# Audio tower with attention and experts: three kinds of small instructions are put elsewhere in their queues

## The chip, the cores and the metric
One core of a Trainium2 chip runs the kernel. The metric is device time in microseconds of one execution, the median of three runs.

## The reference, cut to what matters
Per batch row b (64 of them, 250 time steps, 32 channels in, width 128):
```python
x_diff = differences of x in time
x_emb = x_diff @ W_ve.T + b_ve
h = 0.5 * (ewma(x_emb) + flip(ewma(flip(x_emb)))) @ W_lin.T + b_lin      # two scans, alpha 0.1
n = layernorm(h)
q, k, v = n @ w_qkv.T                                                    # 8 heads of 16
a = softmax(q @ k.T / 4 + bias)                                          # bias falls with distance, one side
h = h + (a @ v) @ w_out.T + b_out
n2 = layernorm(h)
g = top-2 of 8 gates, from n2 pooled over time                           # one choice per batch row
h = h + sum over the 2 experts of g * gelu(gelu(n2 @ w1 + b1) @ w2 + b2)
```

## The kernel before, in words
**Two stages.** In the first, "steps" i = -3 to 63 run a pipeline over the 64 batch rows (`run_pipeline`, L143): step i exponentiates the scores of row i, takes the maxima of row i+2 (head 7 of row i+1), makes q and k of row i+3, and ends rows i-1 and i-2 (projection, second norm, router). In the second (`run_rows`, L1561), the two chosen experts of each row are computed: numbered places n, one for every `hidden` (first product of an expert, GELU, split into two bf16 parts) and every `output` (second product), and after each place a `tail(n)` in which the last two rows (`end[0]` = 62, `end[1]` = 63) finish their first stage. `finish` turns a row's output to tokens and adds h.

**Order by hand.** Every engine has its own in-order queue and its own `iteration(i)`, a loop over heads h = 0 to 7 with ifs that say where each piece of work stands. Engines meet by semaphores only, with counts worked out from the row. `done`, `old`, `nxt`, `mid`, `new`, `here`, `ahead`, `scan` are rows i-2, i-1, i+1, i+2, i+3, i+5, i+6, i+7.

**What each does around the change.** TensorE: per head a pair of `scores_t` (L1289 and L1294) and a pair of `scores` (L1262) into one of two banks each; `scores` of a head waits until VectorE has reduced the head two before it. VectorE: `score_max` (L878) reduces 125 x 500 scores from PSUM to two maxima per head; `max_parts` (L886, L888) splits the 16 maxima of a row into two bf16 parts, SBUF to SBUF; TensorE's `turn_max` (L1280) transposes them, ScalarE copies them out (L669) and SP writes them as two more rows of the stack (L387). `norm2_stats` (L892), `norm2_aggregate` (L896, L898, L899) give mean and variance of row i-2; GpSimd's `deviation` (L540, L542) makes the rstd of them by pow; ScalarE's `normed` (L638) applies it, TensorE's `turn_norm2` (L1214) turns it, `norm2_hi` (L685, ScalarE) and `norm2_low` (L903, VectorE) split it, `router` (L1364) multiplies it and `router_out` (L926, VectorE) copies that out.

**Groups of four rows.** The first norm is computed from products of the inputs for four rows at once, one piece in each step: in step i with i mod 4 = 1, VectorE's two scans (L776, L782) and GpSimd's sum (L516); in i mod 4 = 2 TensorE's `spread_product` (L1197), VectorE's L791, TensorE's `variance` (L1202), VectorE's `variance_out` (L798), GpSimd's `deviation_of_inputs` (L524, pow), ScalarE's L611, TensorE's `turn_rstd`, VectorE's `normed_inputs` (L806) and ScalarE's `normed_high` (L617); in i mod 4 = 3 GpSimd's `normed_low` (L528: xh - high part, 128 x 500, two SBUF inputs) and `parts_of_x` (L534, L536: 128 x 250 each), then SP's DMAs that lay them out by row (L415 to L419, and L428 two steps later). `turn_max` of the step i mod 4 = 2 also waits for the variance's copy, since both use the bank `ps_in`:
```python
                if begins_group(ahead):
                    pe.wait_ge(s_ve1, ahead.group + 1)
```
In steps 1 to 4 of every eight GpSimd also splits a piece of an expert's weights (L548, L550).

**The tail of before:** on TensorE row 63's norm is turned at n = 6 and its router is at n = 8, and the turn waits for the router of row 62 to have been copied out of the bank they share:
```python
                if row.index == B - 1:
                    pe.wait_ge(s_sgo, row.plus(-1).count())
                pe.wait_ge(s_xn2, row.count(NT))
```
The first places n on every engine are hidden(0, 0), hidden(0, 1), hidden(1, 0), output(0, 0), hidden(1, 1), output(0, 1) [n = 5], hidden(2, 0), output(1, 0) and finish(0) [n = 7], hidden(2, 1), output(1, 1), hidden(3, 0), output(2, 0) and finish(1) [n = 11], hidden(3, 1), output(2, 1) [n = 13], hidden(4, 0) [n = 14].

Of the kernel before, what the change touches and what calls it, by code (L numbers as in the profile page):

```python
# [153 lines left out]
def begins_group(row):  # L154

    return row.exists and row.u % U == 0


def phases(nc, h_rows, ws, fills, biases, xt_all, sg_all, identf, attn_b_col, gate_b_row, consts, consts16,
# [7 lines left out]
    with ExitStack() as ctx:  # L167
# [331 lines left out]
        def _(pool):  # L499
# [4 lines left out]
            def differences(group):  # L504
                pool.wait_ge(s_x, group * 16 + 16)
                if group > 0:
                    pool.wait_ge(s_smooth, group * 2)
                pool.tensor_tensor(x_diff[:, 1:T], x_raw[:, 1:T], x_raw[:, 0:T - 1], ALU.subtract).then_inc(s_diff, 1)
# [17 lines left out]
            def normed_low(group):  # L526
                pool.wait_ge(s_xqh, group + 1)
                pool.tensor_tensor(xq[:, 1, :, :], xh[:], xq[:, 0, :, :], ALU.subtract).then_inc(s_xql, 1)  # L528

            def parts_of_x(group):  # L530
                pool.wait_ge(s_smooth, group * 2 + 1)
                if group > 0:
                    pool.wait_ge(s_xer[(group - 1) % 2], 48 * ((group - 1) // 2 + 1))
                pool.tensor_tensor(xe[:, 0, :], xs[:, 0, :], zero[:].broadcast_to([D, T]), ALU.add).then_inc(s_xe, 1)  # L534
                pool.wait_ge(s_xe, group * 2 + 1)
                pool.tensor_tensor(xe[:, 1, :], xs[:, 0, :], xe[:, 0, :], ALU.subtract).then_inc(s_xe, 1)  # L536

            def deviation(row):
                pool.wait_ge(s_ve2, row.count(2))
                pool.tensor_tensor(rs2[0:P, 0, :], ve2[0:P, 0, :], power[0:P, 0:NT], ALU.pow).then_inc(s_rp2, 1)  # L540
                pool.wait_ge(s_rp2, row.count())
                pool.tensor_tensor(rs2[0:P, 1, :], ve2[0:P, 1, :], rs2[0:P, 0, :], ALU.mult).then_inc(s_rs2, 1)  # L542
# [23 lines left out]
            pool.memset(e_wide[:], math.e).then_inc(s_const_e, 1)  # L566

            def iteration(i):
                scan, ahead, here, done = (i.plus(k) for k in (7, 6, 5, -2))
                if begins_group(here) and here.group > 0:  # L570
                    normed_low(here.group)
                    parts_of_x(here.group)
                if begins_group(scan) and scan.group > 0:
                    differences(scan.group)
                if done.exists:
                    deviation(done)
                if begins_group(ahead) and ahead.group > 0:
                    deviation_of_inputs(ahead.group)
                if begins_group(scan) and scan.group > 0:
                    both_averages(scan.group)  # L580
                if i.exists and 1 <= i.u <= 4:
                    split_piece(i.first // L, i.u - 1)
# [4 lines left out]
            n = BATCHES[1][1]  # L587
# [6 lines left out]
        def _(act):  # L594
# [147 lines left out]
            def tail(n):  # L742
                if n == 0:
                    normed(end[0])
                if n == 1:
                    o_turned_out(end[1])
                    norm2_hi(end[0])
                    h2_out(end[1])
                if n == 4:
                    normed(end[1])  # L750
                if n == 6:
                    norm2_hi(end[1])

            run_pipeline(iteration)
# [5 lines left out]
        def _(dve):  # L760
# [25 lines left out]
            def spread_terms(group):  # L786

                dve.wait_ge(s_gx, group + 1)
                if group > 0:
                    dve.wait_ge(s_var, group)  # L790
                dve.scalar_tensor_tensor(y_q[:], ps_in[:, 0:T], spread_g[:, 0:1], xs[:, 0, :], ALU.add,  # L791
                                         ALU.mult).then_inc(s_y, 1)

            def variance_out(group):
                dve.wait_ge(s_var, group + 1)
                if group > 0:
                    dve.wait_ge(s_rp1, group)
                dve.tensor_scalar(ve1[0:P, :], ps_in[0:P, 2 * D:2 * D + NT * U], spread_0[0:P, 0:1], None,  # L798
                                  ALU.add).then_inc(s_ve1, 1)
# [105 lines left out]
            def norm2_low(row):  # L905
                low(row, xt_all[:, row.index, 1, :], norm2_bank(row), xt_all[:, row.index, 0, :], s_x2h, s_x2l)
# [22 lines left out]
            def iteration(i):  # L929
                scan, ahead, new, mid, nxt, old, done = (i.plus(k) for k in (7, 6, 3, 2, 1, -1, -2))  # L930
                scans = begins_group(scan) and scan.group > 0
                begins = begins_group(ahead) and ahead.group > 0
                for h in range(NH):
                    row, g = (nxt, NH - 1) if h == 0 else (mid, h - 1)
                    if row.exists:
                        score_max(row, g)
                    if h == 0 and nxt.exists:
                        max_parts(nxt)
                    if h == 0 and done.exists:
                        norm2_stats(done)  # L940
                    if h == 0 and begins:
                        spread_terms(ahead.group)
                    if h == 1 and done.exists:
                        norm2_aggregate(done)
                    if h == 1 and new.exists:
                        low(new, parts[:, 0:4:3, :], ps_qk[:, 0:2 * T].rearrange("p (a t) -> p a t", a=2),
                            parts[:, 1:3, :], s_qkh, s_qkl)
                    if h == 1 and begins:
                        variance_out(ahead.group)
                    if h == 2 and scans:  # L950
                        ends(scan.group)
                    if h == 3 and scans:
                        average_forward(scan.group)
                    if h == 4 and old.exists:
                        o_normed(old)
                    if h == 4 and scans:
                        average_backward(scan.group)
                    if h == 5 and done.exists:
                        norm2_low(done)
                    if h == 6 and begins:  # L960
                        normed_inputs(ahead.group)
                    if h == 7 and done.exists:
                        router_out(done)
                    at = i.index, h
                    if at == (ROUTE, 6):
                        token_scores(0)
                    if at == (ROUTE + 1, 2):
                        token_weights(0)
                    if at == (ROUTE + 1, 6):
                        token_columns(0)  # L970
                    if at == (ROUTE + 2, 6):
                        pooled_logits(0)
                    if at == (ROUTE + 3, 2):
                        logits(0)
                    if at == (ROUTE + 3, 6):
                        gates(0)
                    if at == (ROUTE + 3, 7):
                        best(0)
                    if at == (ROUTE + 4, 2):
                        best_sum(0)  # L980
                    if at == (ROUTE + 4, 5):
                        choices(0)
                    if at == (ROUTE + 4, 6):
                        choice_weights(0)
                    if at == (ROUTE + 5, 6):
                        choice_columns(0)
                    if at == (ROUTE + 6, 6):
                        choice_biases(0)
# [142 lines left out]
            def tail(n):  # L1131
                if n == 0:
                    norm2_low(end[0])
                if n == 1:
                    norm2_stats(end[1])
                if n == 2:
                    norm2_aggregate(end[1])
                if n == 5:
                    router_out(end[0])
                if n == 7:  # L1140
                    norm2_low(end[1])
                if n == 9:
                    router_out(end[1])

            def route(b):
# [32 lines left out]
        def _(pe):  # L1178
# [361 lines left out]
            def tail(n):  # L1540
                if n == 0:
                    weigh(end[1], 1)
                if n == 1:
                    turn_to_tokens(end[1])
                if n == 2:
                    turn_o(end[1])
                    turn_norm2(end[0])
                if n == 3:
                    project(end[1])
                if n == 5:  # L1550
                    router(end[0])
                if n == 6:
                    turn_norm2(end[1])
                if n == 8:
                    router(end[1])

            run_pipeline(iteration)
# [83 lines left out]
```

## Time and profile before
| what | value |
|---|---|
| median of the runs (range) | 1051.59 us (1050.63 to 1052.87) |
| the profiled execution's own time | 1052.19 us |
| its span, first to last instruction | 1050.4 us |
| TensorE matmul busy | 996.8 us, 95% |
| VectorE busy | 872.3 us, 83% |
| ScalarE busy | 748.3 us, 71% |
| GpSimd busy | 232.1 us, 22% |
| mean granted TensorE clock | 0.996 |

The first stage fills the span up to about 675 us, the experts the rest. PE is TensorE, DVE VectorE, ACT ScalarE, POOL GpSimd. L12 is line 12 of the kernel before. In a timeline the columns are start in us, duration in us, engine, line, operation, output<-input and shapes, count, and in brackets how long the engine had been idle and what ended that. Merged instructions give one duration for all. Ends of matmuls are modelled, and an instruction may start before the recorded end of the one ahead of it on its engine.

### The profile page before, as it was taken

How to read it: one execution, taken by the hardware profiler on the slowest of the kernel's cores; microseconds unless marked ns; L12 is line 12 of the kernel's file. 1: busy time of each engine (PE TensorE's matmuls, PEld its weight loads, DVE VectorE, ACT ScalarE, POOL GpSimd, SP SyncE). 2: the span in 40 equal slices, each digit the busy share in tenths (PEclk: the TensorE clock that was granted, in tenths of full speed). 3: DMA queues.
4: the chain of work that ended last, by engine and by line, in shares of the span. 5: the costliest groups of instructions: out<-in, count | busy, mean ns of one | idle time of the engine just before them, and what ended most of it. 6: DMA issues, size and time to landing. Idle time of an engine off the chain costs nothing.

```text
span 1050.4 us, 28545 instructions
## 1 busy us (share of the span) xinstructions
PE 996.8 (95%) x9600; PEld 812.3 (77%) x9600; DVE 872.3 (83%) x2014; ACT 748.3 (71%) x1837; POOL 232.1 (22%) x326
## 2 busy tenths in 40 slices
PE   3799999999999999999999999989999999999997
PEld 2577777777777777777777777768888888888886
DVE  6788888888888888888888888468888988888886
ACT  2267777777777777777777777857777767777775
POOL 4222232232232232232232211105900000000000
PEclk9999999999999999999999999989999999999999
DMA  2312322322322322322322221101111111111111
GB/s 52 95 49 81 86 57 79 85 59 81 84 59 80 84 59 79 86 59 80 85 60 79 81 59 46 37 24 43 50 50 45 47 47 47 49 50 48 46 48 41
DMA packets 115002, 64.97 MB, mean 62 GB/s; under 512 B 74637, under 2 KB 113813, under 8 KB 114865
## 3 DMA queue, kind: packets, MB, share of 16 engines
q1 hardware_dynamic: 114145, 62.94, 22.1%
q8 instruction: 86, 1.41, 0.6%
q10 hardware_dynamic: 720, 0.20, 0.1%
q14 instruction: 51, 0.42, 0.1%
HBM read 15.36 MB, written 16.38 MB: 30 GB/s over the span
## 4 chain that ended last, share of the span: by engine, by line
PE 71%; DVE 23%; issue 3%; DMA 1%; ACT 1%; SPq 1%; POOL 0%; DVEq 0%; ACTq 0%
DVE mx L878 10%; PE ps_s L1262 8%; PE ps_qk L1510 8%; PE ps_in L1510 8%; PE ps_s L1494 8%; PE ps_st L1494 7%; PE ps_st L1289 7%; PE ps_o L1310 6%; PE ps_st L1294 3%; PE ps_tail L1340 3%; DVE parts L903 3%; PE ps_tail L1323 3%; PE ps_tail L1521 2%; PE ps_qk L1214 2%; DVE st L892 2%
## 5 line engine op out<-in xcount | busy, mean ns | idle before, releaser
L878 DVE TENSOR_REDUCE mx<-ps_s 125x2 f32<-125x500 f32 x512 | 333.6, 671 | 83.0 <-PE ps_s L1262 81.3
L662 ACT ACTIVATE pt<-ps_st 125x500 f32<-125x500 f32 x512 | 296.5, 596 | 94.7 <-PE ps_st L1294 92.6
L1262 PE MATMUL ps_s<-stacks 96*125 96x250 bf16 x1024 | 201.2, 279 | 14.2 <-DVE mx L878 11.7
L1289 PE MATMUL ps_st<-stacks 100*125 100x250 bf16 x1024 | 203.2, 280 | 1.0 <-ACT pt L662 0.4
L1109 DVE TENSOR_TENSOR stacks<-stacks 128x1000 bf16<-128x1000 f32 x128 | 154.0, 1203 | 4.4
L1262 PEld LDWEIGHTS ps_s<-stacks 96*125 96x125 bf16 x1024 | 124.8, 140 | 32.6 <-DVE mx L878 30.1
L1294 PE MATMUL ps_st<-bf_consts 125*125 125x250 bf16 x512 | 140.5, 274 | 0.0
L1289 PEld LDWEIGHTS ps_st<-stacks 100*125 100x125 bf16 x1024 | 115.8, 137 | 31.2 <-ACT pt L662 21.5
L1310 PE MATMUL ps_o<-pt,v_sb 125*17 125x250 f32 x2048 | 134.0, 379 | 0.0
L732 ACT ACTIVATE stacks<-ps_st,b_sel 128x250 f32<-128x250 f32 x256 | 99.1, 472 | 38.5 <-PE ps_st L1494 38.5
L1107 DVE CAST stacks<-stacks 128x1000 bf16<-128x1000 f32 x128 | 87.0, 680 | 47.4 <-PE ps_qk L1510 25.8
L540 POOL TENSOR_TENSOR rs<-ve,power 125x2 f32<-125x2 f32 x64 | 45.1, 705 | 333.9 <-DVE ve L899 333.9
L732 ACT ACTIVATE stacks<-ps_s,b_sel 128x250 f32<-128x250 f32 x256 | 99.0, 470 | 17.8 <-PE ps_s L1494 16.2
L1510 PE MATMUL ps_in<-stacks,ws 128*128 128x250 bf16 x768 | 93.9, 272 | 0.6 <-DVE stacks L1109 0.6
L1494 PE MATMUL ps_st<-xt_all,ws 128*128 128x250 bf16 x768 | 93.4, 270 | 0.0
L1494 PE MATMUL ps_s<-xt_all,ws 128*128 128x250 bf16 x768 | 92.9, 269 | 0.2 <-ACT stacks L732 0.2
L1510 PE MATMUL ps_qk<-stacks,ws 128*128 128x250 bf16 x768 | 92.7, 269 | 0.0
L1510 PEld LDWEIGHTS ps_in<-stacks,ws 128*128 x768 | 75.0, 98 | 9.3 <-issue 0.9
L1494 PEld LDWEIGHTS ps_st<-xt_all,ws 128*128 x768 | 74.9, 98 | 8.0 <-issue 0.4
L1494 PEld LDWEIGHTS ps_s<-xt_all,ws 128*128 x768 | 74.0, 97 | 8.5 <-issue 0.6
L1510 PEld LDWEIGHTS ps_qk<-stacks,ws 128*128 x768 | 74.5, 97 | 7.8
L1310 PEld LDWEIGHTS ps_o<-pt,v_sb 125*17 125x17 f32 x2048 | 47.3, 97 | 43.0 <-issue 9.1
(209 smaller groups left out, 1570.7 us busy)
## 6 DMA issues: line engine op xcount, KB each, us to landing
stacks<-parts SPq DMA_DIRECT2D x384, 62.5 KB, 2.6
h_rows<-h_all SPq DMA_DIRECT2D x64, 125.0 KB
stacks<-h_rows SPq DMA_DIRECT2D x64, 125.0 KB
out_h<-stacks SPq DMA_DIRECT2D x64, 125.0 KB
wf<-in_w SPq DMA_DIRECT2D x16, 256.0 KB, 3.4
xq_rows<-xq SPq DMA_DIRECT2D x48, 62.5 KB
xe_rows<-xe SPq DMA_DIRECT2D x48, 62.5 KB, 2.4
x_raw<-in_x SPq DMA_DIRECT2D x16, 125.0 KB, 3.5
```

Of the source, the lines that this page charges most:

```text
L540: pool.tensor_tensor(rs2[0:P, 0, :], ve2[0:P, 0, :], power[0:P, 0:NT], ALU.pow).then_inc(s_rp2, 1)
L662: act.activation(pt[0:P, h, :, :].rearrange("p a t -> p (a t)"), ps_st[h % 2][0:P, 0:NT * T], ACT.Exp, scale=LAMBDA).then_inc(s_exp, 1)
L732: last = act.activation(hid[:, k, c, :], ps_h[2 * k + half][:, j * T:(j + 1) * T], ACT.Gelu, bias=b1_sel[:, c, k, b:b + 1])
L878: dve.tensor_reduce(mx[0:P, h * NT:(h + 1) * NT], ps_s[h % 2][0:P, 0:NT * T].rearrange("p (a t) -> p a t", a=NT), AX_X, ALU.max).then_inc( ...
L1107: dve.tensor_copy(hid_h[:, k, :, :], hid[:, k, :, :]).then_inc(s_hh, 1)
L1109: dve.tensor_tensor(hid_l[:, k, :, :], hid[:, k, :, :], hid_h[:, k, :, :], ALU.subtract).then_inc(s_hl, 1)
L1262: last = pe.matmul(ps_s[h % 2][0:P, t * T:(t + 1) * T], head(0, row, h, ROWS_MAX, t * P, P), head(1, row, h, ROWS_MAX, 0, T), start=True, ...
L1289: pe.matmul(ps_st[h % 2][0:P, t * T:(t + 1) * T], head(1, row, h, ROWS_ALL, t * P, P), head(0, row, h, ROWS_ALL, 0, T), start=(t == 0), st ...
L1294: pe.matmul(blocks, identb[0:P, 0:P], diag[0:P, :, :], start=False, stop=True, skip_group_check=True).then_inc(s_st, 1)
L1310: last = pe.matmul(ps_o[CG * j:CG * j + VW, 0:T], v_sb[0:P, row.slot, k, HG * g + j, :], pt[0:P, HG * g + j, k, :], start=(k == 0), stop=( ...
L1494: last = pe.matmul(dst, ws[:, e[s], wp, c * D:(c + 1) * D], xt_all[:, b, xp, :], start=(n == 0), stop=(n == 2))
L1510: last = pe.matmul(ps_e[k][:, 0:T], ws[:, e[s], wp, HID + c * D:HID + (c + 1) * D], part[:, k, c, :], start=(c == 0 and n == 0), stop=(c = ...
```

## The change
On VectorE `variance_out` goes ahead of `norm2_aggregate` and `low` in its step. On GpSimd `normed_low` waits until VectorE has made the low part of the next row's maxima, and `parts_of_x` comes behind the rstd of row i-2. In the tail, norm, turn, splits and router of row 63 come at later places n.
```diff
@@ GpSimd, iteration
                 if begins_group(here) and here.group > 0:
+                    if nxt.exists:
+                        pool.wait_ge(s_ml, nxt.count())
                     normed_low(here.group)
-                    parts_of_x(here.group)
                 if begins_group(scan) and scan.group > 0:
                     differences(scan.group)
                 if done.exists:
                     deviation(done)
+                if begins_group(here) and here.group > 0:
+                    parts_of_x(here.group)
@@ ScalarE, tail
-                if n == 4:
+                if n == 8:
                     normed(end[1])
-                if n == 6:
+                if n == 10:
                     norm2_hi(end[1])
@@ VectorE, iteration
+                    if h == 1 and begins:
+                        variance_out(ahead.group)
                     if h == 1 and done.exists:
                         norm2_aggregate(done)
                     if h == 1 and new.exists:
                         low(new, parts[:, 0:4:3, :], ps_qk[:, 0:2 * T].rearrange("p (a t) -> p a t", a=2),
                             parts[:, 1:3, :], s_qkh, s_qkl)
-                    if h == 1 and begins:
-                        variance_out(ahead.group)
@@ VectorE, tail
-                if n == 2:
+                if n == 3:
                     norm2_aggregate(end[1])
-                if n == 5:
+                if n == 6:
                     router_out(end[0])
-                if n == 7:
+                if n == 11:
                     norm2_low(end[1])
-                if n == 9:
+                if n == 14:
                     router_out(end[1])
@@ TensorE, tail
-                if n == 6:
+                if n == 10:
                     turn_norm2(end[1])
-                if n == 8:
+                if n == 13:
                     router(end[1])
```

## Rows read from the trace of the kernel before
**Rows 1.** Windows, steps 3 and 0: us; busy (count) by engine; PEclk, DMA share, GB/s
```profile
352.16:362.02 9.86, 9.22 (x100) 7.33 (x99) 8.61 (x22) 7.92 (x20) 3.26 (x5) 1.00 0.22 58
362.02:371.31 9.29, 9.22 (x101) 7.33 (x99) 7.70 (x22) 7.29 (x19) 1.49 (x3) 1.00 0.34 93
```
**Rows 2.** Timeline of DVE in step 3
```profile
353.64 0.39 DVE L886 CAST mxp<-mx 125x16 bf16<-125x16 f32 x1
354.07 0.53 DVE L888 TENSOR_TENSOR mxp<-mx,mxp 125x16 bf16<-125x16 f32 x1
...
356.50 1.87 DVE L878 TENSOR_REDUCE mx<-ps_s 125x2 f32<-125x500 f32 x3
```
**Rows 3.** Timeline of DVE in step 0
```profile
363.50 0.17 DVE L886 CAST mxp<-mx 125x16 bf16<-125x16 f32 x1
363.71 0.17 DVE L888 TENSOR_TENSOR mxp<-mx,mxp 125x16 bf16<-125x16 f32 x1
...
364.78 0.24 DVE L896 BATCH_NORM_AGGREGATE mv<-st 125x2 f32<-125x6 f32 x2
365.05 0.17 DVE L898 TENSOR_SCALAR ve<-mv 125x2 f32<-125x2 f32 x1
...
365.79 1.87 DVE L878 TENSOR_REDUCE mx<-ps_s 125x2 f32<-125x500 f32 x3
```
**Rows 4.** Timeline of POOL in step 3
```profile
352.87 1.14 POOL L528 TENSOR_TENSOR xq<-xh,xq 128x500 bf16<-128x500 f32 x1 [5.17 <-ACT xq L617]
353.96 0.61 POOL L534 TENSOR_TENSOR xe<-xs,zero 128x250 bf16<-128x250 f32 x1
```
**Rows 5.** Timeline of PE in step 3, the fourth scores
```profile
357.22 0.43 PE L1262 MATMUL ps_s<-stacks 96*125 96x250 bf16 x2 [0.64 <-DVE mx L878]
```
**Rows 6.** Waits from 60 to 660 us: total us, times, longest
```profile
PE ps_in L1280 <- DVE ve L798: 5.5, 14, 0.4
```
**Rows 7.** Timeline of PE in step 2
```profile
344.21 0.60 PE L1202 MATMUL ps_in<-own,y_q 128*125 128x4 f32 x4
...
345.91 0.21 PE L1280 MATMUL ps_in<-bf_consts,mxp 125*32 125x125 bf16 x1 [0.40 <-DVE ve L798]
...
346.97 0.38 PE L1262 MATMUL ps_s<-stacks 96*125 96x250 bf16 x2
```
**Rows 8.** Timeline of DVE in step 2
```profile
345.55 0.22 DVE L798 TENSOR_SCALAR ve<-ps_in,spread 125x8 f32<-125x8 f32 x1
345.68 0.67 DVE L878 TENSOR_REDUCE mx<-ps_s 125x2 f32<-125x500 f32 x1
```
**Rows 9.** Timeline of PE among the first experts
```profile
687.15 1.45 PE L1494 MATMUL ps_s<-xt_all,ws 128*128 128x250 bf16 x12
692.71 0.68 PE L1214 MATMUL ps_o<-identf,xn 125*128 125x125 f32 x2 [4.11 <-DVE sg_all L926]
693.18 2.71 PE L1510 MATMUL ps_in<-stacks,ws 128*128 128x250 bf16 x12
...
696.11 1.99 PE L1494 MATMUL ps_st<-xt_all,ws 128*128 128x250 bf16 x12
698.65 0.19 PE L1364 MATMUL ps_o<-wrh,xt_all 128*125 128x9 bf16 x1 [0.55 <-DVE xt_all L903]
```
**Rows 10.** Timeline of DVE among the first experts
```profile
689.53 1.20 DVE L1109 TENSOR_TENSOR stacks<-stacks 128x1000 bf16<-128x1000 f32 x1
692.09 0.48 DVE L1121 SCALAR_TENSOR_TENSOR stacks<-stacks,weight_bc 128x250 f32<-128x250 f32 x1 [1.35 <-ACT stacks L740]
```
**Rows 11.** Window among the first experts, columns as in rows 1 (0.57 is PEclk)
```profile
692.70:698.00 5.30, 5.29 (x28) 4.02 (x28) 1.97 (x3) 2.01 (x7) 0.00 (x0) 0.57 0.00 0
```
**Rows 12.** The chain that ended last: start, us, what
```profile
700.44 1.29 PE ps_s L1494 x12
```
**Rows 13.** Timeline of PE in the ramp
```profile
35.91 0.68 PE L1214 MATMUL ps_in<-identf,rs_wide 125*128 125x125 f32 x2 [0.33 <-ACT rs_wide L611]
```
**Rows 14.** The page's groups: busy us, mean ns, idle before, releasers
```profile
L1289 PE MATMUL ps_st<-stacks 100*125 100x250 bf16 x1024 | 203.2, 280 | 1.0 <-ACT pt L662 0.4 <-DMA stacks<-mxt 0.3
```

More of the change, by code:

```diff
@@ L568, in iteration @@
             def iteration(i):
-                scan, ahead, here, done = (i.plus(k) for k in (7, 6, 5, -2))
+                scan, ahead, here, nxt, done = (i.plus(k) for k in (7, 6, 5, 1, -2))
                 if begins_group(here) and here.group > 0:
+                    if nxt.exists:
+                        pool.wait_ge(s_ml, nxt.count())
                     normed_low(here.group)
-                    parts_of_x(here.group)
                 if begins_group(scan) and scan.group > 0:
```

## The prediction
> **What bounds the kernel now.** I read, in this order, the page's busy shares (the table above), the waits summed over the audio rows, the same four consecutive steps cut out by windows, and the timelines of VectorE, GpSimd and TensorE inside these steps. A "step" is one pass of the pipeline, i; its place in a group of four is i mod 4. TensorE is busy almost throughout, so a step lasts as long as its matmuls plus the few places where TensorE waits. Steps 3 and 0 of a group give TensorE the same work, 9.22 us busy in both, and yet step 3 lasts 9.86 us and step 0 9.29 us [rows 1]. The 0.57 us between them are idle TensorE, and the reader is to find them on VectorE. In step 3 its two small instructions on the maxima, L886 and L888, take 0.39 and 0.53 us [rows 2]; in step 0 they take 0.17 each [rows 3]. GpSimd runs L528 and L534 just then [rows 4], and L886 ends where L528 ends, L888 where L534 ends. Everything behind them on VectorE is late: the reduction of head 1 starts 4.34 us into step 3 (356.50 - 352.16) [rows 1, 2], but 3.77 us into step 0 (365.79 - 362.02) [rows 1, 3], and TensorE's fourth scores start 0.72 us behind it [rows 2, 5]. In step 2 TensorE waits in another place: L1280, the turn of the maxima, waits for the variance's copy L798, 0.40 us, 14 times [rows 6, 7].
>
> **Variance copied first.** Nothing is added; L798 goes ahead of the two aggregates, their two scalars and the low part L903, and carries its wait for TensorE's product L1202 with it. The five instructions from L896 to L903 take 1.01 us (364.78 to 365.79 in step 0 [rows 3]), so that without them VectorE would come to L798 at 345.55 - 1.01 = 344.54 [rows 8], but the product ends at 344.21 + 0.60 = 344.81 [rows 7], so with a few hundredths for the semaphore it starts at 344.85. A wait of 0.31 us is added. Behind it on VectorE's queue stand the aggregate (GpSimd's rstd and ScalarE's norm hang on it, and the norm isn't reached before the turned maxima are out), L903 (SP's last two stack DMAs, behind four that still issue) and then the reduction of head 1, which starts at 345.68 + 0.31 = 345.99 [rows 8]. TensorE's L1280 finds its value at 345.07 and need not wait, which alone would give 0.46 us (the 0.40 and the restart). But the fourth scores need head 1's maximum: 345.99 + 0.72 = 346.71, against 346.97 now [rows 7]. That is 0.26 us, less 0.04 for a restart behind a wait: 0.22 us, 14 times: **3.1 us**. Ends: nothing, if the product comes 0.2 us later than its modelled end, and 14 x 0.46 = 6.4 us, if VectorE didn't have to wait. I take the middle, since the product's end is a row.
>
> **Low part behind the maxima.** L528 moves to the end of L888 and adds a wait on GpSimd; queued behind it are the rstd of the row two back and then the parts of x. In step 0, where the maxima are undisturbed, L888 ends 1.86 us into the step (363.71 + 0.17 - 362.02) [rows 1, 3]. L528 would run from about 1.94 to 3.08 with its 1.14 us [rows 4]. The rstd needs L899, the twin behind L898, which starts at 3.03 [rows 3]: later than that, so it isn't delayed. L534 and its fellow come after it, under reductions that read PSUM, and a reduction keeps its 0.67 us whatever GpSimd does. Its readers on SP: the low part's DMA comes behind SP's stack DMAs, and the group is first used two steps (some 19 us [rows 1]) later, so 1.1 us of lateness is hidden, and so are the parts of x and the expert weights' split behind them. VectorE gets back 0.22 + 0.36 = 0.58 us [rows 2, 3], TensorE the 0.57 us between the steps, in 14 full groups: **8.0 us**. What VectorE does under L528 now: the statistics, a PSUM reduction, the aggregates at 2.76 and L898 at 3.03 [rows 1, 3]. Did the port stay taken until 3.08, L898 would lose 0.05 us, and an aggregate that needs it up to 0.32. From rows 2 and 4, L886 would have done its usual 0.17 us from 353.86 on, 0.15 before L528's recorded end, so I take the port as free at 2.93, ahead of L898, and cost it at nothing. Bounds: 14 x 0.57 = 8.0 and 14 x (0.57 - 0.32) = 3.5 us.
> The Trainium skill, page "SBUF — State Buffer", section "SBUF: two separate sides", says that a GpSimd instruction and a VectorE one with two SBUF inputs or in a two-port mode exclude each other for a whole instruction; the ends in rows 2 and 4 agree. By the same rule L898, an fp32 SBUF scalar operation, stands in the way of L528's new place: the sum would be 0.7 us smaller.
>
> **Last row's norm and router.** Same instructions, other places; no DMA is moved, SP's queue holds only the spills and the outputs. Now TensorE stops 4.11 us ahead of L1214 for the router's copy L926, which is queued on VectorE behind L1121, which waits for ScalarE's expert output, itself behind a norm that waits for GpSimd [rows 9, 10]. Then its clock is down: the granted clock is 0.57 of full from 692.7 to 698.0 [rows 11], 1.2 GHz for most of it. Twelve matmuls take 2.71 and 1.99 us [rows 9] in place of 1.45: 1.80 us, and some 0.3 in the two turns, 2.1 in all. The router then waits 0.55 us for L903 [rows 9]. Sum 4.11 + 2.1 + 0.55 = 6.8, with small restarts 7.0. What is late next: the turn of row 0's output. Two blocks of 1.29 us [rows 12] from 687.15 [rows 9] bring TensorE there at 689.73. It needs L1121, and VectorE's order up to L1109 at 689.53 doesn't change (the aggregate only trades places with a scaling), so L1121 follows at 690.65 and ends with its 0.48 us at 691.13 [rows 10]. TensorE waits 1.4 us. The new places of turn, low part and router then come with 0.2 us or more to spare by the same counting. 7.0 - 1.4 = **5.6 us**. Bounds: 7.0, if the wait is hidden, and 3.5, if 1.4 us of idleness lower the clock again. The nearest rows are the 4.11 us that did and the 0.40 to 0.55 us that didn't; 1.4 is nearer to the short ones.
>
> **The ramp.** TensorE waits 0.33 us for the first group's rstd [rows 13], which hangs on L798, now earlier; and L886 is disturbed there too. 0.3 us, between 0 and 0.5.
>
> **Sum.** 3.1 + 8.0 + 5.6 + 0.3 = 17.0 us off the profiled execution's 1052.19 (span 1050.4) gives 1035.2, span 1033.4. That execution is 0.6 us above the median of 1051.59, so the forecast is **1034.6**.
>
> **Rivals.**
> *The whole wait is won* (0.12): the product is there when VectorE comes, and L1280's 0.46 us go entirely; 3.3 more, 1031.3. Against it: the product's modelled end.
> *The port is met again* (0.13): an aggregate or L898 is blocked under L528, 0.16 us per group (the aggregate until 2.93): 2.2 us less, 1036.8; with 0.32, 1039.1. The rule cited above is of this kind, at 0.05 us per group, 1035.3. For it: GpSimd's span there is new. Against: L898 starts behind the inferred release.
> *The clock falls in the new wait* (0.08): 2.1 us less, 1036.7.
> *The third step's gain is given back* (0.09): SP issues the maxima's DMA at an unchanged time, for its queue is full of input rows in step 3; TensorE, 0.57 us earlier, waits at L1289 in step 1. Or the port wasn't the cause of the long L886 and L888, and then the move does nothing. Either way 8.0 less, 1042.6. Against: the page has 0.3 us of such waits in 1024 instructions [rows 14], and L886 and L888 end with GpSimd's.
> *Slower* (0.03): VectorE's new wait. With W for it, head 1's reduction and so the fourth scores come W later, and each group gains 0.53 - W. At W = 0.53 the first part is worth nothing, at 1.7 us it has eaten all the others (13.9 us over 14 groups is 0.99, and 0.15 for what a measurement can tell). W = 1.9 gives 1034.6 + 14 x 1.59 = 1056.9. Nothing shows a product 1.6 us behind its modelled end.
> The forecast itself has 0.52, and 0.03 is for gains that cancel.
>
> **How the numbers follow.** The cases from 1031.3 to 1039.1 hold 0.85, and their bounds combine to 1030 below and 1041 above; that is the range, and the 1042.6 and the slower case stay out. A measurement of this kernel can tell about 0.2%, 2.1 us, from no change. All but the last rival and the cancelling lie far beyond that: faster 0.94, same 0.03, slower 0.03.
>
> **What would show it.** Windows of step 3 at 9.29 us and of step 2 about 0.22 us shorter; L886 and L888 at 0.17 us in every step but perhaps the first; L528 beginning behind L888; L896 and L898 unchanged (else the port rival); no wait of L1280 for L798, and in its place 0.2 us ahead of the fourth scores in step 2, with a VectorE wait of 0.3 us ahead of L798. In the experts: one wait of 1.4 us ahead of L1521 in place of 4.11, granted clock 1.00 throughout. A step 3 above 9.6 us, or more than a wait or two for the maxima's DMA, would prove the second part wrong; a dip of the clock near 690 us the third.

## The result, and the profile after

The changed kernel takes **1035.09 us** (four runs, 1033.88 to 1035.33), the kernel before, run beside it, 1051.57 us (1050.63 to 1052.87): ratio 0.984, 95% interval 0.9823 to 0.9857, faster by 16.5 us (1.6%). The forecast was 1034.6. The profiled execution took 1034.9 us with a span of 1033.1. In the kernel after, the lines of VectorE, TensorE and ScalarE near the change stand four higher than before (L1266 is the `scores` that was L1262, L802 the variance's copy that was L798). In e5 and e8 they stand two higher than before, in e6 three and in e7 six; what a row does is told by its operation and tiles.

First the windows of steps 2 and 3 of one group and of step 0 behind them, columns as in [rows 1]:
```profile
335.22:345.78 10.56, 10.51 (x109) 8.30 (x107) 8.58 (x25) 7.51 (x19) 2.49 (x3) 1.00 0.36 98
345.78:355.07 9.29, 9.22 (x101) 7.33 (x99) 8.04 (x22) 7.82 (x20) 3.25 (x5) 1.00 0.24 63
355.07:364.35 9.28, 9.21 (x100) 7.32 (x99) 7.69 (x22) 7.29 (x19) 1.50 (x3) 1.00 0.34 93
```
Step 3 now lasts as long as step 0; in [rows 1] it was 0.57 us longer. Step 2 is 10.56 us; it ran from 341.40 to 352.16 before, 10.76.

**Step 3.** The timeline of VectorE in it, beside [rows 2, 3]:
```profile
347.26 0.17 DVE L890 CAST mxp<-mx 125x16 bf16<-125x16 f32 x1
347.47 0.18 DVE L892 TENSOR_TENSOR mxp<-mx,mxp 125x16 bf16<-125x16 f32 x1
347.56 0.48 DVE L896 BATCH_NORM_STATS2 st<-h_all 125x6 f32<-125x128 f32 x2
...
348.54 0.24 DVE L900 BATCH_NORM_AGGREGATE mv<-st 125x2 f32<-125x6 f32 x2
348.81 0.17 DVE L902 TENSOR_SCALAR ve<-mv 125x2 f32<-125x2 f32 x1
```
The timeline of GpSimd in the same step, beside [rows 4]:
```profile
347.73 1.14 POOL L528 TENSOR_TENSOR xq<-xh,xq 128x500 bf16<-128x500 f32 x1 [5.75 <-DVE mxp L892]
349.12 0.70 POOL L540 TENSOR_TENSOR rs<-ve,power 125x2 f32<-125x2 f32 x1 [0.26 <-DVE ve L903]
```
The two parts of the maxima take 0.17 and 0.18 us where they took 0.39 and 0.53. L528 waits for them and is still over 0.26 us before the rstd can begin. L528 is recorded from 347.73 to 348.87: the second of the two statistics and the aggregates lie under it, L902 only with its first 0.06 us, and all keep their times.

**Step 2.** The timeline of VectorE, beside [rows 8]:
```profile
337.77 0.67 DVE L882 TENSOR_REDUCE mx<-ps_s 125x2 f32<-125x500 f32 x1
338.67 0.23 DVE L802 TENSOR_SCALAR ve<-ps_in,spread 125x8 f32<-125x8 f32 x1 [0.23 <-PE ps_in L1206]
338.81 0.24 DVE L900 BATCH_NORM_AGGREGATE mv<-st 125x2 f32<-125x6 f32 x2
...
339.82 1.87 DVE L882 TENSOR_REDUCE mx<-ps_s 125x2 f32<-125x500 f32 x3
```
VectorE waits for TensorE's product. Head 0's reduction begins at 337.77 and head 1's at 339.82, 2.05 us apart; in [rows 8] and the row ahead of it (343.96 and 345.68) it was 1.72. The wait costs VectorE 0.33 us, of which the bracket shows 0.23. The waits from 60 to 640 us after, beside [rows 6]:
```profile
POOL xq L528 <- DVE mxp L892: 71.3, 14, 5.8
DVE ve L802 <- PE ps_in L1206: 3.2, 14, 0.2
PE ps_s L1266 <- DVE mx L882: 0.7, 3, 0.2
```
The wait of TensorE's turn for the variance's copy (5.5 us, 14 times) is gone from the list, VectorE's new one is in it.

**The experts.** The timeline of TensorE among the first of them, beside [rows 9]:
```profile
679.56 0.48 PE L1525 MATMUL ps_tail<-identf,stacks 128*125 128x128 f32 x2 [1.30 <-DVE stacks L1125]
...
683.74 0.38 PE L1218 MATMUL ps_o<-identf,xn 125*128 125x125 f32 x2
...
688.16 0.19 PE L1368 MATMUL ps_o<-wrh,xt_all 128*125 128x9 bf16 x1
...
688.67 1.46 PE L1498 MATMUL ps_s<-xt_all,ws 128*128 128x250 bf16 x12
```
The timeline of VectorE there, beside [rows 10]:
```profile
677.91 1.20 DVE L1113 TENSOR_TENSOR stacks<-stacks 128x1000 bf16<-128x1000 f32 x1
679.03 0.47 DVE L1125 SCALAR_TENSOR_TENSOR stacks<-stacks,weight_bc 128x250 f32<-128x250 f32 x1
```
One wait of 1.30 us, for L1125, has taken the place of 4.11; the turn and the router of row 63 come without one in the lists. The windows from the first `hidden` to the one of n = 14, before and then after, columns as in [rows 1]:
```profile
675.38:705.80 30.42, 24.93 (x220) 20.50 (x219) 18.83 (x40) 19.09 (x50) 2.87 (x4) 0.89 0.12 35
663.75:688.67 24.92, 22.77 (x219) 19.16 (x218) 18.89 (x40) 19.18 (x51) 2.60 (x4) 1.00 0.15 43
```
The granted clock of this stretch was 0.89 in the mean and is 1.00.

### The profile page after: what moved, and what is told of

It is laid out like the page before. It is cut to its first block, busy times and chain, and to the rows that moved or that the text cites. A ratio compares the mean times of both kernels' runs of the same rounds, so it can differ in the third digit from the quotient of the medians.

```text
span 1033.1 us, 28560 instructions
## 1 busy us (share of the span) xinstructions
PE 996.2 (96%) x9600; PEld 810.0 (78%) x9600; DVE 863.3 (84%) x2014; ACT 745.1 (72%) x1837; POOL 232.0 (22%) x326
## 3 DMA queue, kind: packets, MB, share of 16 engines
q8 instruction: 86, 1.41, 0.6%
## 4 chain that ended last, share of the span: by engine, by line
PE 78%; DVE 17%; issue 2%; DMA 1%; SPq 1%; ACT 1%; DVEq 0%; ACTq 0%
PE ps_s L1266 9%; DVE mx L882 9%; PE ps_st L1498 8%; PE ps_qk L1514 8%; PE ps_s L1498 8%; PE ps_o L1314 8%; PE ps_in L1514 8%; PE ps_st L1293 8%; PE ps_st L1298 3%; PE ps_tail L1344 3%; PE ps_tail L1327 3%; PE ps_tail L1525 2%; PE ps_qk L1218 2%; DVE parts L907 2%; PE ps_o L1368 2%
## 5 line engine op out<-in xcount | busy, mean ns | idle before, releaser
L1266 PE MATMUL ps_s<-stacks 96*125 96x250 bf16 x1024 | 201.8, 279 | 6.0 <-DVE mx L882 2.0
L1113 DVE TENSOR_TENSOR stacks<-stacks 128x1000 bf16<-128x1000 f32 x128 | 153.9, 1203 | 4.4
L1266 PEld LDWEIGHTS ps_s<-stacks 96*125 96x125 bf16 x1024 | 123.6, 140 | 28.3 <-DVE mx L882 25.8
L1298 PE MATMUL ps_st<-bf_consts 125*125 125x250 bf16 x512 | 140.3, 274 | 0.0
L1111 DVE CAST stacks<-stacks 128x1000 bf16<-128x1000 f32 x128 | 87.0, 680 | 43.3 <-PE ps_qk L1514 24.1
```

Of the source, the lines that this page charges most:

```text
L1111: dve.tensor_copy(hid_h[:, k, :, :], hid[:, k, :, :]).then_inc(s_hh, 1)
L1113: dve.tensor_tensor(hid_l[:, k, :, :], hid[:, k, :, :], hid_h[:, k, :, :], ALU.subtract).then_inc(s_hl, 1)
L1266: last = pe.matmul(ps_s[h % 2][0:P, t * T:(t + 1) * T], head(0, row, h, ROWS_MAX, t * P, P), head(1, row, h, ROWS_MAX, 0, T), start=True, ...
L1298: pe.matmul(blocks, identb[0:P, 0:P], diag[0:P, :, :], start=False, stop=True, skip_group_check=True).then_inc(s_st, 1)
```

## The experiments

There are ten kernels. Times are medians; the interval is that of the ratio to the kernel before, run beside them on the same chip (1051.69 us beside e1 to e4, 1051.26 beside e5 to e8, 1051.55 beside e9 and e10).

### Each part alone: e1, e2, e3
e1 has only the VectorE block of the diff, e2 only the GpSimd block, e3 only the three tail blocks.

> The kernel before with the variance's copy first and nothing else. My theory: VectorE now waits about 0.3 us for the product (0.23 us in the trace of the whole change), so the fourth scores come only 0.20 to 0.26 us earlier: 14 x 0.22 = 3.1 us, and 0.3 in the ramp, so about 1048.2 us. Step 2 of a group from 10.76 to about 10.55 us, step 3 still 9.86, L1280's 14 waits of 0.40 us gone. Rival: the whole wait is won, 14 x 0.46 = 6.4 us, about 1044.9, step 2 at 10.30.

> The kernel before with GpSimd's two edits and nothing else. My theory: L886 and L888 keep their 0.17 us in every step, step 3 lasts 9.29 us in place of 9.86, 14 x 0.57 = 8.0 us, about 1043.5 us; step 2 keeps its 10.76 and L1280 its waits. Rival: the long L886 and L888 don't come from GpSimd's instructions; no change, 1051.6 us.

> The kernel before with the tail's places and nothing else. My theory: 4.11 us of waiting, 0.55 us and 2.1 us of low clock go, 1.3 to 1.4 us of waiting ahead of L1521 come: 5.5 us less, about 1046.1, granted clock 1.00 among the first experts. Rival: 1.4 us of idleness lowers the clock too, 3.5 us less, 1048.1.

| kernel | us | ratio, interval | off the kernel before |
|---|---|---|---|
| e1, variance first | 1048.74 | 0.9971 (0.996 to 0.9983) | 2.95 |
| e2, GpSimd | 1043.35 | 0.992 (0.9907 to 0.9934) | 8.34 |
| e3, tail | 1046.77 | 0.9952 (0.9938 to 0.9966) | 4.92 |

All three came near what was expected; the parts add to 16.2 us and the whole is 16.5, so they hardly touch each other. The waits tell them apart as they should: in e1 VectorE's wait for the product is there (3.1 us, 14 times) and TensorE's for the copy is not; in e2 and e3 it is the other way round (5.5 us, 14 times).

### The wait of VectorE: e4
The copy of the variance goes between the aggregates' scalars and the low part, instead of ahead of both:
```diff
-                    if h == 1 and begins:
-                        variance_out(ahead.group)
                     if h == 1 and done.exists:
                         norm2_aggregate(done)
+                    if h == 1 and begins:
+                        variance_out(ahead.group)
```


> The changed kernel, but the variance's copy stands between the aggregates' scalars and L907, so VectorE has 0.42 us of work while the product is made. My theory: no wait of VectorE, head 1's reduction starts where it did before the change, and the value is still in time for L1284: step 2 gains 0.46 us against before in place of 0.20, so 14 x 0.25 = 3.4 us below the changed kernel, about 1031.7, step 2 at 10.30. Rival: what is left in step 2 is not VectorE's wait, and the time stays at 1035.1.

**1031.4 us**, ratio 0.9809 (0.9795 to 0.9822). The window of step 2, columns as before:
```profile
332.37:342.68 10.31, 10.31 (x109) 8.34 (x107) 8.56 (x25) 7.51 (x19) 2.50 (x3) 1.00 0.37 100
```
The step is 0.25 us shorter than in the changed kernel, and 0.45 shorter than before: what was written as a rival, that the whole 0.46 us is won, is what one gets where VectorE fills the time with the 0.4 us of aggregates and scalars. The changed kernel wins less than half of it because its copy stands too early. Fourteen times 0.25 is 3.5 us; 3.7 were measured between the medians.

### The place of the low part: e5, e6, e7, e8
e5 takes the wait for the maxima away; L528 then starts when ScalarE's high part is there. e6 keeps the wait but leaves `parts_of_x` in its old place behind `normed_low`, ahead of the rstd. e7 waits for the statistics instead of the maxima. e8 puts both behind the rstd.
```diff
@@ e5
-                    if nxt.exists:
-                        pool.wait_ge(s_ml, nxt.count())
@@ e6
                     normed_low(here.group)
+                    parts_of_x(here.group)
...
-                if begins_group(here) and here.group > 0:
-                    parts_of_x(here.group)
@@ e7
-                    if nxt.exists:
-                        pool.wait_ge(s_ml, nxt.count())
+                    if done.exists:
+                        pool.wait_ge(s_st2, done.count(NT))
+                    elif nxt.exists:
+                        pool.wait_ge(s_ml, nxt.count())
@@ e8
-                if begins_group(here) and here.group > 0:
-
-                    if nxt.exists:
-                        pool.wait_ge(s_ml, nxt.count())
-                    normed_low(here.group)
...
                 if done.exists:
                     deviation(done)
                 if begins_group(here) and here.group > 0:
+                    if not done.exists:
+                        pool.wait_ge(s_ml, nxt.count())
+                    normed_low(here.group)
                     parts_of_x(here.group)
```


> The changed kernel without GpSimd's wait for the maxima's low part; the parts of x stay behind the rstd. My theory: L528 starts with the high part as before and blocks only L890 (0.39 us in place of 0.17); L892, whose partner L534 is gone from there, keeps 0.17. 14 x 0.22 = 3.1 us above the changed kernel, about 1038.2, step 3 at about 9.51 us. Rival, the move alone does it and the wait is superfluous: 1035.1. Rival, it is L528 that disturbs both: 1043.

> The changed kernel with the wait, but the parts of x directly behind the low part again. My theory: L534 starts at 3.0 us of step 3 and blocks the scalar operations L902 and L903 (fp32, SBUF to SBUF) that stand at 3.03: L902 takes about 0.17 + 0.45 us, head 1's reduction comes 0.45 us later, and the rstd comes behind L536. Step 3 at about 9.75 us, 14 x 0.45 = 6.3 us above the changed kernel, about 1041.4. Rival: only instructions with two SBUF inputs meet GpSimd, a scalar operation on two elements does not; TensorE is late only by what ScalarE's norm loses to the late rstd, and the time stays within 1 us of 1035.1.

> The changed kernel, but L528 waits for the statistics L896 of row i-2 in place of the maxima's low part, so that it starts about 0.35 us later, at about 2.25 us of step 3, and lies over the aggregates L900 (2.76) and the scalar L902 (3.03) until 3.4, inferred release 3.24. Theory A: L902 is blocked, 0.17 to 0.38 us, and L900 is not; step 3 at 9.50, 3 us above the changed kernel, 1038. Theory B: the aggregates need the port too; L900 takes 0.24 + 0.45 us, step 3 at about 9.75, 1041. Theory C: neither; 1035.1.

> The changed kernel, but low part and parts of x both behind the rstd, with no wait of their own (one for the first group, where there is no rstd). My theory: L528 then lies under reductions from PSUM and L926 (one SBUF input), nothing is blocked, and its DMAs still have a step's time: 1035.1, step 3 at 9.29. Rival: the layout DMAs of SP, now 1.2 us later, hold up the queue or the group's first row: slower by up to 1 us a group, 1050.

| kernel | us | ratio, interval | above e8 |
|---|---|---|---|
| e5, no wait | 1038.15 | 0.9873 (0.9858 to 0.9888) | 3.0 |
| e6, parts of x ahead of the rstd | 1040.27 | 0.9897 (0.9882 to 0.9912) | 5.2 |
| e7, low part behind the statistics | 1039.17 | 0.9887 (0.9871 to 0.9902) | 4.1 |
| e8, low part behind the rstd | 1035.12 | 0.9846 (0.9833 to 0.9859) | 0 |

**e5** shows both halves of GpSimd's part. L534 has left the place where it met the low part of the maxima; L528 still meets the cast, which is long in VectorE's timeline:
```profile
349.22 0.40 DVE L888 CAST mxp<-mx 125x16 bf16<-125x16 f32 x1
349.65 0.17 DVE L890 TENSOR_TENSOR mxp<-mx,mxp 125x16 bf16<-125x16 f32 x1
```
0.23 us over 14 groups is 3.2; 3.0 measured. In this order of GpSimd's work the wait is worth that, the move of the parts of x the other 5 us of the 8.

**e6**, the timeline of VectorE in step 3:
```profile
350.14 0.17 DVE L901 TENSOR_SCALAR ve<-mv 125x2 f32<-125x2 f32 x1
350.22 0.58 DVE L902 TENSOR_SCALAR ve<-mv 125x2 f32<-125x2 f32 x1
```
That of GpSimd:
```profile
350.15 0.62 POOL L534 TENSOR_TENSOR xe<-xs,zero 128x250 bf16<-128x250 f32 x1
```
And that of ScalarE:
```profile
352.48 0.88 ACT L641 ACTIVATE xn<-h_all,rs 125x128 f32<-125x128 f32 x2 [0.68 <-POOL rs L542]
```
L534 starts 0.01 us behind the first of the two scalars, and it is the second that is held, 0.58 us for 0.16. The reductions behind it are 0.42 us late and TensorE's fourth scores wait 0.48. I had expected 1041.4; 0.42 a group would be 5.9 us above e8, and 5.2 were measured. The norm of ScalarE waits 0.68 us for the rstd, which had slipped behind the parts of x, and TensorE does not feel that: there was slack in the norm's chain. e9 will use it up.

**e7** asks which of VectorE's small instructions need the port at all, the way to SBUF that, as the prediction has it, VectorE and GpSimd can't both hold. The timeline of VectorE in step 3:
```profile
350.49 0.24 DVE L902 BATCH_NORM_AGGREGATE mv<-st 125x2 f32<-125x6 f32 x2
350.76 0.47 DVE L904 TENSOR_SCALAR ve<-mv 125x2 f32<-125x2 f32 x1
351.14 0.16 DVE L905 TENSOR_SCALAR ve<-mv 125x2 f32<-125x2 f32 x1
```
The timeline of GpSimd:
```profile
350.07 1.13 POOL L528 TENSOR_TENSOR xq<-xh,xq 128x500 bf16<-128x500 f32 x1 [6.15 <-DVE st L898]
```
The aggregates lie wholly under L528 (350.07 to 351.20) and take their 0.24 us. The scalar on two elements takes 0.47 for 0.17: 0.30 us, and fourteen times that is 4.2, the 4.1 measured. That is theory A, which I had put at 3 us. The scalar ends at 351.23, so its own 0.17 us, if they are the last of the record, began at 351.06, 0.14 before L528's recorded end; in e6 the same working gives 0.13 (350.64 against 350.77), and from [rows 2, 4] the prediction had 0.15.

The Trainium skill, page "SBUF — State Buffer", section "SBUF: two separate sides", has the port held for the whole of a GpSimd instruction. In e7 the scalar is held 0.30 us and so nearly to L528's end, which agrees but for the last 0.14 us. The Trainium skill, page "Perfetto Trace Analysis", section "GPSIMD Engine Instruction", places the recorded end of a GpSimd instruction that writes at the moment when the last bytes are acknowledged. No run here shows which moment that is, but it would fit a port that is free 0.14 us ahead of the record, and a loss of nothing in the changed kernel, where the rule taken by the record gave 0.05 us a group.

**e8** is as fast as the change. GpSimd's order alone, rstd first, does what the added wait does: the wait is not needed.

### Moving work out of the way of the fourth scores: e9 and e10
TensorE's fourth scores need head 1's maximum, and ahead of its reduction VectorE does all that stands at h = 1. The timeline of TensorE in step 3 of the changed kernel:
```profile
349.38 0.27 PE L1298 MATMUL ps_st<-bf_consts 125*125 125x250 bf16 x1
349.49 0.38 PE L1266 MATMUL ps_s<-stacks 96*125 96x250 bf16 x2
...
349.92 0.27 PE L1298 MATMUL ps_st<-bf_consts 125*125 125x250 bf16 x1
350.27 0.43 PE L1266 MATMUL ps_s<-stacks 96*125 96x250 bf16 x2
```
The third scores begin 0.11 us behind L1298, the fourth 0.35. The difference of 0.24 stands in none of the waits of PE, and the step's busy time of 9.22 in 9.29 us hides it: ends of matmuls are modelled. But the queue of weight loads, PEld, shows it. Its timeline in the same step, and its row of the waits from 60 to 640 us in the changed kernel:
```profile
350.26 0.19 PEld L1266 LDWEIGHTS ps_s<-stacks 96*125 96x125 bf16 x2 [0.31 <-DVE mx L882]
PEld ps_s L1266 <- DVE mx L882: 21.2, 73, 0.5
```
These are 73 waits where PE itself lists 3. e9 puts the aggregates and their scalars behind head 1's reduction, e10 the low part:
```diff
@@ e9
-                    if h == 1 and done.exists:
-                        norm2_aggregate(done)
...
+                    if h == 2 and done.exists:
+                        norm2_aggregate(done)
@@ e10
-                    if h == 1 and begins:
-                        variance_out(ahead.group)
                     if h == 1 and done.exists:
                         norm2_aggregate(done)
-                    if h == 1 and new.exists:
+                    if h == 1 and begins:
+                        variance_out(ahead.group)
+                    if h == 2 and new.exists:
                         low(new, parts[:, 0:4:3, :], ps_qk[:, 0:2 * T].rearrange("p (a t) -> p a t", a=2),
                             parts[:, 1:3, :], s_qkh, s_qkl)
```


> The changed kernel, but the aggregates and their two scalars (0.42 us of VectorE) come behind the reduction of head 1, in every step of the first stage. My theory: the fourth scores wait for that reduction in all steps, 0.12 us in steps 0 and 3, 0.24 in step 1, 0.20 in step 2, each with 0.04 of restart; all of it goes, and GpSimd's rstd and ScalarE's norm, 0.5 us later, are absorbed: 31 x 0.16 + 15 x 0.28 + 14 x 0.24 = 12.5 us below the changed kernel, about 1022.6, steps 0 and 3 at about 9.13 us. Rival: the late rstd holds up ScalarE's norm by 0.35 us and the exponentials behind it, and this takes the gain back: 1035.

> The changed kernel, but L907, the low part of q and k (0.59 us), comes behind the reduction of head 1 and the variance's copy directly ahead of that reduction, behind the aggregates. My theory: what counts is only what stands between the reductions of heads 0 and 1; the same gain as with the aggregates moved, about 1022.6, since SP issues its last two stack DMAs behind four others and reaches them at most 0.3 us later. Rival: stack and maxima rows, issued later on SP, come too late for TensorE: waits at L1293 for stacks<-mxt, gain given back, 1030 to 1035.

**e9: 1051.4 us**, ratio 0.9996 (0.9987 to 1.0005). My theory fell: the kernel is 16 us slower than the change and no faster than the kernel before. The rival beside it had named the late rstd and the norm behind it, but put the norm's delay at 0.35 us and the time at 1035. In e9 the timeline of GpSimd in step 2:
```profile
348.24 0.71 POOL L540 TENSOR_TENSOR rs<-ve,power 125x2 f32<-125x2 f32 x1 [6.46 <-DVE ve L903]
```
The timeline of ScalarE:
```profile
349.25 0.88 ACT L642 ACTIVATE xn<-h_all,rs 125x128 f32<-125x128 f32 x2 [0.82 <-POOL rs L542]
```
The timeline of TensorE:
```profile
348.75 1.04 PE L1314 MATMUL ps_o<-pt,v_sb 125*17 125x250 f32 x16
350.27 0.40 PE L1218 MATMUL ps_qk<-identf,xn 125*128 125x125 f32 x2 [0.48 <-ACT xn L642]
```
And the waits of e9 from 60 to 640 us:
```profile
ACT xn L642 <- POOL rs L542: 52.2, 58, 1.1
PE ps_qk L1218 <- ACT xn L642: 31.8, 57, 0.8
```
The fourth scores' wait has gone: in step 2 they begin 0.11 us behind L1298 (347.89 to 348.00), like the third, and of PEld's 73 waits one is left. But the aggregates feed GpSimd's rstd, that ScalarE's norm, that the turn L1218, and the turn stands in TensorE's queue ahead of the scores of the later heads. The aggregates start 1.16 us later than they would directly behind the wait for the product (346.48 to 347.64, under the low part and a reduction), and the turn's chain had less slack than that: TensorE waits for the norm 57 times, 31.8 us. Between these 31.8 us and the 16.3 by which e9 stands above the change lie 15.5 us. I take them for the gain at the fourth scores, eaten twice over; that is worked out from the sum, and what such a gain is worth by itself e10 shows. I had looked for what stood behind the aggregates, and not for who hangs on them.

**e10: 1024.91 us** (1023.68 to 1026.0), ratio 0.9744 (0.9731 to 0.9757), 2.6% below the kernel before and 1% below the change: it beats both. The norm's chain is left as it was; what moved later is the low part. Two DMAs hang on it, and TensorE's turn L1218 too, which writes the bank that it reads:
```python
                if row.plus(5).exists:
                    pe.wait_ge(s_qkl, row.plus(5).count())
```
In step 3 of e10 the low part is over at 345.01 (344.34 + 0.67) and that turn begins at 346.55, so there were 1.5 us to spare. The windows of steps 0 to 3 of one group:
```profile
311.75:320.75 9.00, 9.00 (x100) 7.35 (x99) 7.67 (x22) 7.28 (x19) 2.74 (x5) 1.00 0.34 90
320.75:330.26 9.51, 9.41 (x100) 7.31 (x99) 8.93 (x27) 7.39 (x19) 1.71 (x4) 1.00 0.28 77
330.26:340.57 10.31, 10.30 (x108) 8.34 (x107) 8.55 (x25) 7.51 (x19) 2.49 (x3) 1.00 0.33 86
340.57:349.58 9.01, 9.01 (x100) 7.36 (x99) 8.02 (x22) 7.81 (x20) 3.24 (x5) 1.00 0.28 78
```
The group lasts 37.83 us; in the change it lasts 38.65 (316.42 to 355.07), before 39.42 (322.60 to 362.02). Step 3 gives 0.28 us against the change, step 0 of the same group 0.35 (9.35 there), step 2 the 0.25 that e4 gave, and step 1 is 0.06 longer. TensorE is busy for the whole of steps 0, 2 and 3. Fourteen groups of 0.82 are 11.5 us, and 10.2 were measured; 1022.6 had been expected. The missing 2 us or so are partly in two waits of TensorE for the maxima's DMA (1.2 us) and three for `o_n` (1.4 us) that the list of e10 has and the change's has hardly: TensorE is now early enough to meet them. PEld's row for the fourth scores has shrunk from 21.2 us in 73 waits to this:
```profile
PEld ps_s L1266 <- DVE mx L882: 3.0, 14, 0.2
```

## Why the prediction came out right, and where it was off

The time is 0.5 us from the forecast. Step by step:

**Variance first, 3.1 us.** Step 2 is 0.20 us shorter against 0.22 foretold, times 14 is 2.8; alone it gave 2.95. VectorE's wait was foretold at 0.31 us and costs 0.33. TensorE's turn of the maxima no longer waits, and the fourth scores hang on head 1's maximum instead. The product is there when its modelled end says: the assumption on which the middle between the two bounds was taken. The rival of the whole wait did not occur here, and e4 shows what it needs.

**Low part behind the maxima, 8.0 us.** Step 3 lost exactly the 0.57 us; alone it gave 8.3. The port rival did not occur: L902 starts at 348.81 and takes 0.17 us, though L528 is recorded until 348.87. What I had left open, whether an aggregate needs the port, e7 answers: it doesn't, so that the lower bound of 3.5 us was too careful on that side. L528 and L534 as the causes of the long L886 and L888 are shown one by one: in e5 L534 is gone from there and the low part is short again, and with the added wait of the changed kernel the cast is short too. That GpSimd's L534 holds other small instructions as well, e6 shows.

**Tail, 5.6 us.** The timeline of TensorE before, its first place of the experts and its place n = 14:
```profile
675.38 1.45 PE L1494 MATMUL ps_s<-xt_all,ws 128*128 128x250 bf16 x12
...
705.80 1.45 PE L1494 MATMUL ps_s<-xt_all,ws 128*128 128x250 bf16 x12
```
The first of them after:
```profile
663.75 1.45 PE L1498 MATMUL ps_s<-xt_all,ws 128*128 128x250 bf16 x12
```
From the one place to the other it was 30.42 us before and is 24.92 after (663.75 to 688.67): 5.5 us. Alone it gave 4.9, and the interval of its ratio (3.6 to 6.5 us) holds both. The new wait was foretold at 1.4 and is 1.30, and the granted clock stayed up, so the rival of the clock did not occur. Two things were not foretold. The low part of row 63 ends at 688.01, so the router begins 1.41 us behind the product ahead of it (686.75 to 688.16), where 1.29 is the usual distance: 0.12 us are lost where 0.2 were to be spare. And under VectorE's L1111 and L1113 GpSimd's two instructions of the rstd (677.37 to 679.17) take 1.06 and 0.66 us, where in step 3 the first takes 0.70. Before, among the first experts, they took 0.80 and 1.17 and the norm waited for them; now the norm begins only at 682.20, and the long times cost nothing.

**The ramp, 0.3 us.** The experts begin 11.63 us earlier (675.38 to 663.75). Fourteen groups at 0.77 are 10.8, so 0.8 us came in the ramp and in the steps behind the last full group, where 0.3 were foretold and 0.5 was the upper bound. The prediction named the disturbed L886 there without a price: in the ramp of before L886 takes 0.67 us and L888 0.53 (39.51 and 40.22), together 0.86 more than undisturbed. Most of that is lost again at once. The timeline of TensorE after, in the ramp:
```profile
45.32 0.67 PE L1293 MATMUL ps_st<-stacks 100*125 100x250 bf16 x2 [1.11 <-DMA stacks<-mxt]
```
Before, this one came at 45.78 after a wait of 0.32: TensorE is there 1.25 us earlier and keeps 0.46. That is the mechanism of the rival in which a DMA gives the gain back. It strikes once, not in every group. The 0.46 us are inside the prediction's bounds. Another 0.41 us came at about 54 us, where TensorE's matmuls change from long to short: L1294 still takes 0.42 us at 54.49 before and 0.27 at 55.53, and after the change its L1298 takes 0.27 from 53.92 on, at a granted clock of 1.00 in both. In e4 it has happened by 49.58. No run shows that this moment belongs to the change, so these 0.41 us may be chance.

**Sum.** The rows give 2.8 + 8.0 + 0.8 + 5.5 = 17.1 us, and the spans differ by 17.3 (1050.4 to 1033.1), where 17.0 were foretold; the medians differ by 16.5, since the profiled execution of before was 0.6 us above its median and that of after 0.2 below. That the rows' sum came within 0.1 us of 17.0 is partly luck: the first part was sized 0.3 us too large, and the 0.41 us of the ramp stood in no term. What the prediction did not see is that head 1 costs TensorE a quarter of a microsecond in steps 3 and 0 as well. It took step 0 as undisturbed because PE's rows show no wait; so it left the larger gain, that of e10, unnamed. The trace of before has it, in the timeline of PEld in step 0 and in PEld's waits from 60 to 640 us:
```profile
366.51 0.19 PEld L1262 LDWEIGHTS ps_s<-stacks 96*125 96x125 bf16 x2 [0.31 <-DVE mx L878]
PEld ps_s L1262 <- DVE mx L878: 25.0, 58, 0.9
```

## What to carry to other kernels

When a late instruction is to go earlier on an in-order engine, put it where its input has just arrived: one place too early turned 6 us of gain into 3 (e4). Before moving one later, follow who hangs on it to the bottleneck's queue, and how soon: the low part, with two DMAs and a turn 1.5 us later behind it, gave 6.5 us (e10 over e4), the aggregates, with a norm and a turn behind them, lost 16. Compare the spacing of like instructions within one step, and read the waits of the weight loads beside those of the matmuls, since a busy share of 99% hid 0.24 us per step here.

## What the runs showed of the hardware

- An aggregate (125x6 in, 125x2 out) runs at its usual time under a GpSimd instruction with two SBUF inputs (0.24 us for two in e7), and so does the second of the two statistics (0.48 us for both in the change), while a scalar operation on two elements per partition is held nearly until that one is over, 0.30 us in e7 and 0.42 in e6. So in these runs it was not the size of VectorE's instruction that decided whether it was held, but its kind. The Trainium skill, page "VectorE: DVE Perf Modes", section "The perf-mode tier table (the rule you actually need)", lists this scalar operation on fp32 in SBUF among those that run in a doubled mode, which agrees with the scalar being the one held.
- If a held instruction's usual time is the last of its record, it begins to run 0.13 us (e6) to 0.15 us [rows 2, 4] ahead of GpSimd's recorded end. This is an estimate: recorded spans on GpSimd are rough.
- 1.30 us without a matmul left TensorE's granted clock at 1.00, while after 4.11 us the stretch stood at 0.57 [rows 11].
